# Convolution ahead of the older block's scan, one seam addition per block, and an attention norm computed one stage earlier

**Profile.** One profiled execution on the slowest core, in us unless ns is written; L12 is line 12 of the kernel. 1 busy time (PEld: TensorE's weight loads), 2 busy tenths in 40 slices (PEclk: granted clock), 3 DMA queues, 4 the chain that ended last, 5 costly groups with the idle time before them and its releaser, 6 DMA issues.

```text
span 3601.8 us, 38064 instructions; the slowest of 8 cores (3574.0 to 3601.8 us)
## 1 busy us (share of the span) xinstructions
PE 3434.7 (95%) x15608; PEld 1540.3 (43%) x15608; DVE 1335.3 (37%) x1377; ACT 861.1 (24%) x820; POOL 119.1 (3%) x229
## 2 busy tenths in 40 slices
PE   4899999999999998899999999999999999999993
PEld 1344444444444443344444444444444444444441
DVE  3557775506666676513344220111122200001115
ACT  3445553215555431111211100100110000000100
POOL 0000000000000000000000000000000000000000
PEclk9789999999999999999999999999999999999997
DMA  6334446944444446543466344343356744443332
GB/s 143 59 59 76 77 71 129 208 74 75 69 68 69 71 76 149 103 41 36 64 101 94 36 38 45 39 41 33 35 80 99 116 40 38 40 47 35 39 33 94
DMA packets 65084, 255.39 MB, mean 71 GB/s; under 512 B 7312, under 2 KB 7440, under 8 KB 52496
## 3 DMA queue, kind: packets, MB, share of 16 engines
q0 software_dynamic: 32400, 177.22, 40.5%
q1 hardware_dynamic: 32512, 75.73, 6.7%
HBM read 555.97 MB, written 25.17 MB: 161 GB/s over the span
## 4 chain that ended last, share of the span: by engine, by line
PE 80%; DVE 10%; ACT 3%; issue 3%; DMA 3%; SPq 0%; DVEq 0%; ACTq 0%
PE P L371 78%; DVE cbuf L874 3%; DMA xr<-x 2%; DVE drv L898 2%; DVE drv L894 1%; DVE drv L904 1%; PE P L391 1%; DMA xh<-x 1%; ACT L45 1%; DVE cbuf L884 1%; ACT ebuf L655 0%; ACT dkb L663 0%; ACT gth L687 0%; PE P L435 0%; ACT ebuf L658 0%
## 5 line engine op out<-in xcount | busy, mean ns | idle before, releaser
L371 PE MATMUL P<-ln,wB 128*128 128x512 bf16 x3968 | 893.1, 387 | 0.0
L371 PE MATMUL P<-ln,wD 128*128 128x512 bf16 x3072 | 663.9, 379 | 0.0
L371 PE MATMUL P<-attn,wD 128*128 128x512 bf16 x3072 | 663.5, 379 | 0.0
L371 PE MATMUL P<-fuse,wE 128*128 128x512 bf16 x3072 | 663.4, 379 | 0.0
L371 PEld LDWEIGHTS P<-ln,wB 128*128 128x128 bf16 x3968 | 394.5, 99 | 488.9 <-issue 80.3
L972 DVE SCALAR_TENSOR_TENSOR fuse<-P,usc_s,gtmp 128x1024 bf16<-128x1024 f32 x96 | 123.3, 1284 | 1034.5 <-PE P L371 1034.5
L371 PE MATMUL P<-comb,wC 128*128 128x512 bf16 x2048 | 455.2, 385 | 22.7 <-ACT attn L709 22.7
L371 PEld LDWEIGHTS P<-ln,wD 128*128 128x128 fp8e4 x3072 | 300.6, 98 | 363.8 <-issue 2.3
L371 PEld LDWEIGHTS P<-attn,wD 128*128 128x128 fp8e4 x3072 | 300.6, 98 | 363.1 <-issue 1.1
L371 PEld LDWEIGHTS P<-fuse,wE 128*128 128x128 fp8e4 x3072 | 300.6, 98 | 362.5
L746 ACT ACTIVATE gtmp<-P,gsc_s 128x1024 bf16<-128x1024 f32 x96 | 106.9, 1113 | 895.7 <-PE P L371 895.7
(11 more groups left out here) (85 smaller groups left out, 1412.3 us busy)
## 6 DMA issues: line engine op xcount, KB each, us to landing
wB<-wig POOLq DMA_DIRECT2D x64, 1024.0 KB, 10.2
wD<-wgu POOLq DMA_DIRECT2D x96, 512.0 KB, 8.4
wC<-wo POOLq DMA_DIRECT2D x32, 1024.0 KB, 10.5
wE<-wd POOLq DMA_DIRECT2D x32, 768.0 KB, 10.8
xf<-x SPq DMA_DIRECT2D x32, 512.0 KB, 10.7
xr<-x SPq DMA_DIRECT2D x64, 256.0 KB, 6.1
out<-ost SPq DMA_DIRECT2D x32, 512.0 KB, 5.1
x2scr<-attn SPq DMA_DIRECT2D x32, 256.0 KB, 6.6
```

The lines of the kernel that those rows point to most:

```text
L371: mm = t.matmul(ps[:, sub * TS:(sub + 1) * TS], w[:, w0 + k * 128:w0 + (k + 1) * 128], mov[:, k * TH + sub * TS:k * TH + (sub + 1) * TS], ...
```

**Timings so far.**

| | before |
|---|---|
| time, median of 3 runs | 3583.46 us (3582.66 to 3760.84) |
| profiled execution, its own time | 3603.35 us |
| span of its slowest core (core 1) | 3601.8 us |
| spans of the other cores | 3574.0 to 3598.5 us |
| TensorE busy (PE) | 3434.7 us, 95% |
| VectorE busy (DVE) | 1335.3 us, 37% |
| ScalarE busy (ACT) | 861.1 us, 24% |
| GpSimd busy (POOL) | 119.1 us, 3% |
| `xr<-x` loads, from issue to landing | 6.1 us, 64 times |

**Computes.**

```python
h = layernorm(x)
proj = h @ in_w.T                       # 2048 -> 4096
gate = sigmoid(h @ gate_w.T)            # 2048 -> 4096
conv = silu(conv_b + causal depthwise convolution of proj, 4 taps)
dt = softplus(per head of 64: sum(conv * dt_w) + dt_b)
s_t = exp(-dt * exp(A_log)) * s_{t-1} + dt * Bp * conv      # scan over tokens
x = x + layernorm(((Cp * s + Dp * conv) * gate) @ out_w.T)  # 4096 -> 2048
f = layernorm(x)
fuse = silu((f @ fp8(gw)) * gs) * ((f @ fp8(uw)) * us)      # 2048 -> 6144
x = x + layernorm((fuse @ fp8(dw)) * ds)                    # 6144 -> 2048
```

**Patch.**

- VectorE's order in stage b: conv(a), chain(a-2), conv(a+1), chain(a-1).
- The seam of half 1 is one addition of three numbers per block. Their weighted sums are made for all blocks at once (`edges`) at the start of c(0).
- Squares and sums of `LN_A0` are taken in c(0) as the attention blocks are evicted; its totals stand between the first two in projections of b(1). The squares of `LN_X2_0` follow evictions 2 to 8 of c(1), its totals projection 9.
- The first two gate projections of half 1 go to P2 and P3 one behind the other, with both Tanh behind them.
- The weights of the decay matmul, block-diagonal, are no longer loaded whole (2 MB); 64 columns are loaded and GpSimd spreads them on chip, 16 blocks deep.
- The last four steps of the first two output projections are taken two and two.

```diff
@@ gpsimd_program
+            def dt_weights(h, cc):
+                i = NCC * h + cc
+                if i >= 16:
+                    g.wait_ge(t_dt, i - 15)
+                g.tensor_copy(bass.AP(dtx, (cc % 16) * 128, [[16 * 128, 128], [64, 2], [1, 64]]),
+                              bass.AP(dtc, 2 * cc, [[2 * NCC, 128], [1, 2], [0, 64]])
+                              ).then_inc(g_dtx, 1)
...
-                        g.dma_start(dtwst[:, :], dtw_h).then_inc(dtw_in, 16)
+                        g.dma_start(dtc[:, :], dtw_h).then_inc(dtw_in, 16)
+                        g.wait_ge(dtw_in, 16)
+                        dt_weights(0, 0)
+                        dt_weights(0, 1)
+                    if n >= 2:
+                        dt_weights(h, cc)
@@ tensor_program, dt_mm
-                if i == 0:
-                    t.wait_ge(dtw_in, 16)
-                    t.wait_ge(s_gth, 2)
-                elif cc == 0:
-                    t.wait_ge(v_m, 2)
+                t.wait_ge(g_dtx, i + 1)
+                if cc == 0:
+                    t.wait_ge(s_gth, NCC * h + 2)
                 else:
                     t.wait_ge(s_e, i)
@@ tensor_program, stage_b and stage_c
+            def first_pair():
+                in_mm(1, 0)
+                t.wait_ge(v_m, 2 * (PART[LN_X1] + 1))
+                totals_wide(LN_A0)
+                in_mm(1, 1)
+                t.wait_ge(v_m, 2 * (PART[LN_A0] + 1))
+                gate_mm(1, 0)
+                gate_mm(1, 1)
...
-                    if h == 1 and d == 4:
+                    if h == 1 and d == 9:
                         t.wait_ge(s_gth, 2 * NCC)
                         t.wait_ge(s_e, 2 * NCC)
-                        totals_wide(LN_A0)
-                    if h == 1 and d == 11:
-                        t.wait_ge(v_m, 2 * (PART[LN_A0] + 1))
                         totals_wide(LN_X2_0)
@@ scalar_program
+AFTER_EVICT_0 = ((0, 4), (4, 8), (8, 12), (12, 14), (14, 15), (15, 16))
+AFTER_EVICT_1 = ((0, 2), (2, 5), (5, 7), (7, 10), (10, 12), (12, 15), (15, 16))
...
             def stage_c0():
                     evict(0, d)
                     if d == 6:
                         inv_std_wide(LN_X1, rA)
+                    if d >= 10:
+                        for q in range(*AFTER_EVICT_0[d - 10]):
+                            s.wait_ge(s_ev, q + 1)
+                            square(LN_A0, tok(attn_0, q), q)
 
             def stage_c1():
-                evict(1, 0)
-                evict(1, 1)
-                for q in range(8):
-                    square(LN_A0, tok(attn_0, q), q)
-                evict(1, 2)
-                for q in range(8, NDC):
-                    square(LN_A0, tok(attn_0, q), q)
-                evict(1, 3)
-                evict(1, 4)
-                inv_std_wide(LN_A0, r_b)
-                for d in range(5, NDC):
-                    for q in range(3 * (d - 5), min(NDC, 3 * (d - 4))):
-                        s.wait_ge(v_x2, 4 * (q + 1))
-                        square(LN_X2_0, tok(attn_0, q), q)
+                for d in range(NDC):
                     evict(1, d)
-                    if d == 11:
+                    if 2 <= d <= 8:
+                        for q in range(*AFTER_EVICT_1[d - 2]):
+                            s.wait_ge(v_x2, 4 * (q + 1))
+                            square(LN_X2_0, tok(attn_0, q), q)
+                    if d == 9:
                         inv_std_wide(LN_X2_0, r_b)
@@ vector_program, conv
                 if h == 0:
-                    v.tensor_copy(tails[:, cc * 3:cc * 3 + 3], pj[:, TH - 3:TH]
-                                  ).then_inc(v_cv, 1)
+                    v.tensor_copy(edge, pj[:, TH - 3:TH]).then_inc(v_cv, 1)
                 else:
-                    for k in (2, 1, 0):
-                        sh = 3 - k
-                        v.wait_ge(v_cv, n + 5 - k)
-                        v.scalar_tensor_tensor(
-                            cbuf[:, c0:c0 + sh], tails[:, cc * 3 + k:cc * 3 + 3],
-                            cv(6 + k, cc), cbuf[:, c0:c0 + sh],
-                            ALU.mult, ALU.add).then_inc(v_cv, 1)
+                    v.wait_ge(v_cv, n + 3)
+                    v.tensor_add(cbuf[:, c0:c0 + 3], cbuf[:, c0:c0 + 3], edge
+                                 ).then_inc(v_cv, 1)
@@ vector_program, stages
             def stage_b(h):
                 for a in range(0, NCC, 2):
+                    conv(h, a)
                     if a >= 2:
                         chain(h, a - 2)
-                    conv(h, a)
+                    elif h == 1:
+                        mean_rstd_wide(LN_A0, r_b, mr_b)
+                    conv(h, a + 1)
                     if a >= 2:
                         chain(h, a - 1)
-                    conv(h, a + 1)
...
             def stage_c0():
+                edges()
...
+                for q in range(1, NDC):
+                    v.wait_ge(s_ev, q + 1)
+                    sums(LN_A0, tok(attn_0, 0), tok(attn_0, q), q)
...
             def stage_c1():
-                v.wait_ge(s_ev, NDC)
-                for q in range(1, NDC):
-                    sums(LN_A0, tok(attn_0, 0), tok(attn_0, q), q)
-                mean_rstd_wide(LN_A0, r_b, mr_b)
```

More of the change, by code:

```diff
@@ L56, in build_nc @@
     wd_h = nc.dram_tensor("wd", [NDC, 128, FI], F32, kind="ExternalInput").ap()
-    dtw_h = nc.dram_tensor("dtw", [128, NCC * 128], F32, kind="ExternalInput").ap()
+    dtw_h = nc.dram_tensor("dtw", [128, 2 * NCC], F32, kind="ExternalInput").ap()
     chanv_h = nc.dram_tensor("chanv", [128, 320], F32, kind="ExternalInput").ap()
@@ L107, in build_nc @@
         v_fin = sem("v_fin")
+        g_dtx = sem("g_dtx")
         t_in = sem("t_in")
@@ L113, in build_nc @@
         v_cv = sem("v_cv")
+        v_edge = sem("v_edge")
         s_X = sem("s_X")
@@ L135, in build_nc @@
         CONST = base
-        DTW = CONST + 3584
-        W = DTW + 8192
+        LNB = CONST + 3712
+        W = LNB + 8192
         T = W + 24576
@@ L159, in build_nc @@
         ones_f = at("ones_f", CONST + 3040, 128, F32)
-        dtwst = at("dtwst", DTW, NCC * 128, BF16)
+        dtc = at("dtc", CONST + 3552, 2 * NCC, BF16)
         wB = [at(f"wB{j}", W + 8192 * j, 2 * D, BF16) for j in range(3)]
@@ L206, in build_nc @@
         tmpA = at("tmpA", RC + 20480, 2 * TH, BF16)
[L207 to L210, removed]
+        r_b = at("r_b", LNB, TH, BF16)
+        mr_b = at("mr_b", LNB + 2048, TH, BF16)
+        dtx = at("dtx", LNB + 4096, 16 * 128, BF16)
+        xr = at("xr", LNB + 4096, 2 * TS, F32)
+        x2r = at("x2r", LNB + 4096, 2 * TH, BF16)
         ost_0 = at("ost_0", T, 2 * TH, F32)
@@ L225, in n_cv @@
         def n_cv(h, cc):
-            return 4 * (cc + 1) if h == 0 else 4 * NCC + 6 * (cc + 1)
+            return 4 * (NCC * h + cc + 1)
         def n_win(n):
@@ L435, in dt_mm @@
                     mm = t.matmul(P[3][:, sub * TS:(sub + 1) * TS],
-                                  dtwst[:, cc * 128:(cc + 1) * 128],
+                                  dtx[:, (cc % 16) * 128:(cc % 16 + 1) * 128],
                                   Xb[:, (cc % 4) * TH + sub * TS:(cc % 4) * TH + (sub + 1) * TS],
@@ L452, in gate_mm @@
                 n = ITEM_B[h] + cc
-                if cc >= 1:
+                if cc >= 2:
                     t.wait_ge(s_gth, NCC * h + cc)
-                else:
-                    t.wait_ge(v_m, 2)
-                gemm(P[2], wB[n % 3], D, ln1, 0, NDC, NDC).then_inc(t_gt, 1)
+                gemm(P[3] if cc == 1 else P[2], wB[n % 3], D, ln1, 0, NDC, NDC
+                     ).then_inc(t_gt, 1)
             def stage_b(h):
@@ L462, in stage_b @@
                         dt_mm(h, a - 2)
-                    if h == 0 and a == 0:
-                        head()
+                    if a == 0:
+                        if h == 0:
+                            head()
+                        else:
+                            first_pair()
                         continue
@@ L509, in stage_c @@
                 gemm(P[1], wC[(n + 1) % 3], 0, comb, 0, 28, NCC)
+                t.wait_ge(v_comb, NCC * h + 30)
+                gemm(P[0], wC[n % 3], 0, comb, 28, 30, NCC)
+                gemm(P[1], wC[(n + 1) % 3], 0, comb, 28, 30, NCC)
                 t.wait_ge(v_comb, NCC * h + 32)
-                gemm(P[0], wC[n % 3], 0, comb, 28, 32, NCC).then_inc(t_o, 1)
-                gemm(P[1], wC[(n + 1) % 3], 0, comb, 28, 32, NCC).then_inc(t_o, 1)
+                gemm(P[0], wC[n % 3], 0, comb, 30, 32, NCC).then_inc(t_o, 1)
+                gemm(P[1], wC[(n + 1) % 3], 0, comb, 30, 32, NCC).then_inc(t_o, 1)
                 for d in range(2, NDC):
@@ L685, in tanh @@
                     s.wait_ge(v_comb, i - 3)
-                ps = P[3] if i == 1 else P[2]
+                ps = P[3] if cc == 1 else P[2]
                 s.activation(tok(gth, cc % 4), ps[:, :], AF.Tanh, scale=0.5
@@ L696, in stage_b @@
                         decay(h, a - 1)
+                    elif h == 1:
```

(45 more changed lines are left out.)

**Forecast.** TensorE was taken to bound the kernel, the change acting only where it waits. Terms -26 - 23 + 2 = -47 us, plus a few us from the dropped 2 MB load, gave 3533 us, range 3516 to 3556.

**After the run.** Run time went down by 1.0%.

The changed kernel took 3546.4 us (median) against 3583.1 us (with one run of it more than in the table above), a ratio of 0.9895 with a 95% interval of 0.9872 to 0.9917: 37 us faster. A second set of runs on another occasion gave the same ratio (0.9895, 0.9873 to 0.9917; 3549.6 us against 3586.8 us). The profile after is from that set and from an execution in which cores 0 to 3 were granted a clock of 0.91 and cores 4 to 7 one of 0.985, so it is read on core 7, whose span is 3546.3 us, and the times of the experiments are medians that leave such executions out.

A forecast was written before the change was run, and what follows sets the result against it.

The forecast's parts named there:

- the whole gain: Decay matmul, half 1: conv first leaves one chain in the loop, 30.5 to an estimated 24 us a pair, about -26 us.
- the price of c(1): Half 1's output projection: moving half 0's squares and sums away lets residual blocks start earlier, -23 us.
- waits of 22.7 us that go: Half 1's output projection: TensorE's 5 waits for evictions, 22.7 us, can go.
- 12 us of clock that come back: Stretch of 198 us at granted clock 0.92, explained by idle gaps: up to 12 us come back without them.
- 9 us of wait ahead of the moved totals: Behind projection 9: 16 residual blocks hardly finish before the totals, so 9 us of wait allowed.
- 3 us at the lower clock: Half 1's output projection: 3 us allowed for the lower clock, within the -23 us.
- the forecast had 55: Half 1's output projection: residual blocks start some 55 us earlier once half 0's squares and sums are moved.
- a block every 7 us: Half 1's output projection: residual blocks wait for `xr` (6.69 us idle), so they come every 7 us.
- The new start of b(1): Start of half 1: decay matmul must wait for the Tanh that empties its accumulator, about 2 us cost.
- the totals there: Start of half 1: the totals moved there cost what they saved.
- the 2 MB load: Head of the kernel: the load is gone, gaining a few us.
- The feared slowdown of half 0: Half 0: pairs stretch from 28.5 to 30.5 us (+28), squares stall evictions (+15): 3603 us; slower, chance 0.03.

**Why the prediction was right in its direction and too large by 13 us.**

The forecast was 3533 us, 50 us less than before; measured were 3546 us, 37 us less.

The main cause of the measured gain is b(1), as forecast. Its pairs of blocks went round a loop of VectorE and ScalarE with two scans and two convolutions in it, 30.5 us a pair against 28.5 us of TensorE work, and TensorE waited 26.0 us in 14 pieces for the decay. The forecast was that convolution first would leave one scan in the loop and take all of it away. It did: no such wait is left, and b(1) took 460.9 us where it had taken 482.3, although it took on the norm's totals (3.4 us) and 1.7 us of new waits; with the norm put back into c(1) and the new order kept it took 456.8 us, and the kernel 3552.2 us against 3586.5: 34 of the 37 us are there without the norm's move. The forecast put the whole gain down to the order and named no share for the shorter seam, which these runs separate. With VectorE's old order and the new seam the period was 29.16 us, the waits were 6.5 us and the kernel took 9 us more; with the new order and the old three-step seam there was no wait and no loss (3550.2 against 3549.6 us). The order is sufficient for this wait; the seam without it took away about three quarters.

The step that failed is the price of c(1), the forecast of -23 us. It was made of waits of 22.7 us that go and 12 us of clock that come back, less 9 us of wait ahead of the moved totals and 3 us at the lower clock. Measured on the slowest core on either side (of cores 4 to 7), c(1) became 10.6 us shorter, and 6.1 of those us belong to other terms: 2.7 us are the last piece of the decay's wait, and 3.4 us are the totals that went to b(1). TensorE's waits for evictions and totals did not shrink there: 27.3 us before, 28.2 us after (22.2 ahead of the totals and 6.0 for evictions). Over the four cores they were 23.6 to 27.3 us before and 15.5 to 28.2 us after. So the term that was mis-sized is the 9 us of wait allowed for: it measured 28.2 us on the slowest core, 22.2 of them ahead of the totals.

The mechanism behind that term was right in one half. The squares and sums of half 0's norm did hold back the start of the residual blocks. With them gone the blocks started 64 us earlier, counted from the start of c(1) (20 us behind it in place of 84), where the forecast had 55. But those squares and sums were not what TensorE waited for. In the kernel before ScalarE took them from 1308 to 1347 us on core 1, and TensorE ran through without a wait until 1380 us. Its first wait for an eviction stands behind a square that waited for a residual block, and that block had waited 6.69 us for its part of `x` up to 1380.43 us:

```profile
1381.27 1.06 ACT L623 ACTIVATE sqb<-attn 128x1024 f32<-128x1024 bf16 x1 [12.91 <-DVE attn L946]
1382.24 1.00 ACT L709 ACTIVATE attn<-P 128x1024 bf16<-128x1024 f32 x1
...
1383.38 16.84 PE L371 MATMUL P<-comb,wC 128*128 128x512 bf16 x64 [3.28 <-ACT attn L709]
```

What the residual blocks wait for was mis-sized too. The forecast had a block every 7 us. Measured on core 7, blocks 2 to 15 came every 9.0 us ((1390.5 - 1273.6) / 13); before they had come every 7.7 us on core 1. Their own work is 5.5 us a block. The rest is 38.7 us of waits for `x`, at 7 of these 14 blocks, and one wait of 7.5 us for a square that stands behind an eviction.

The reason is that `x` for the residual is loaded one block ahead only: a block's load is issued when the block before has used the buffer, so whatever it takes beyond the 5.5 us of work is waited for. The chain of waits of the changed kernel from 1299 to 1349 us has 41 of its 50 us in four loads (start, us, what):

```profile
1299.87 10.18 DMA xr<-x
...
1310.90 9.03 DMA xr<-x
...
1326.33 12.21 DMA xr<-x
...
1339.40 9.83 DMA xr<-x
```

With the loads four blocks ahead and all else unchanged, blocks came every 5.5 us, TensorE's waits in c(1) went from 28.2 to under 1 us, c(1) took 225.4 us and the kernel 3517.7 us. So the depth of the loads is the cause of both kinds of wait in c(1) of the changed kernel. For the kernel before it is shown in part only: waits for `xr` stand on its chain too, but it had three residual squares ahead of each eviction, an estimated 3 x 5.5 = 16.5 us of block work against 13.8 us of a projection, and deeper loads without the norm's move were not run. With the norm moved back to c(1) and the new order kept, the kernel took 3552.2 us, 3 to 6 us more than the changed one, and the intervals of the two ratios overlap. That is what the move was worth with loads one block ahead; what it is worth with deeper loads is open.

The Trainium skill, DMA: Bandwidth & Descriptors, Anatomy of one DMA, gives for a DMA issued through GpSimd a fit of 2.0 us plus bytes over 436e3; by it 256 KB would take an estimated 2.6 us. The loads of `x` here are issued by SyncE and run beside 1 MB weight loads, so the fit is not tested by them: in c(1) of the changed kernel they landed after 3.1 us at the quickest, 6.0 us in the median and 12.4 us at the longest. Its Rules for kernel authors say to issue a DMA early and wait on it late; with the loads four blocks ahead this case's trace agrees, with 28 us of waits gone.

The clock: the forecast had up to 12 us back from gaps that go and kept 3 us of loss. Against the pace of the same matmuls in the kernel with the loads ahead, which ran at a granted clock of 1.00, c(1) lost an estimated 9 to 10 us before and 2 to 7.5 us after on cores 4 to 7 (its time less its waits, less the 225.0 us that the same work takes with the loads ahead, and before less 3.4 us for the second totals). So about 5 us came back, while gaps remained.

The smaller terms held. The new start of b(1) cost 0.42 us for the mean and 1.26 us for the Tanh, 1.7 us against 2 forecast; the totals there cost what they had cost in c(1), 3.4 us. On cores 4 to 7 the first projection began at 47.8 to 50.2 us, against 53.0 to 54.6 us before, and on the slowest of them b(1) began 4.9 us earlier; that the 2 MB load is what made the difference was read from the traces and not tried alone. The feared slowdown of half 0 did not come: its pairs stayed at 28.5 us, and c(0) had one new wait, of 0.40 us.

**What to carry to other kernels.**

When TensorE waits a little in every turn, write down the whole ring of the other engines and count how often each piece stands in it: putting the piece that feeds the ring ahead of the piece that only consumes was enough here, and a shortened piece then gained nothing more. When a late chain is moved earlier, first price its own links, above all a load that is issued only when its buffer is used up: what it takes beyond the block's own work is waited for, and the median hides the long ones that make the wait (6.0 us against up to 12.4 here). Moving such a chain gained 3 to 6 us, and deepening its loads behind that move 29 to 32.

**What the runs showed of the hardware.**

- A 256 KB load landed after 6.0 us in the median of c(1), but six loads on the late chain took 9.0 to 12.2 us, and each of the six was issued 0.5 to 4.0 us behind the issue of a 1 MB weight load, at a DMA share of 0.61 in that stage. That the weight loads are the cause was not tried. With four blocks in flight the same stage moved 128 in place of 113 GB/s, so the DMA engines had room; the loads took no less time (7.4 us in the median), but VectorE waited for none of them.

```profile
xr<-x SPq DMA_DIRECT2D x30, 256.0 KB, 6.0
```

- GpSimd's spreading of the decay weights (64 copies of 128x128) added some 71 us of its busy time (189.7 against 119.1 us), while VectorE's operations kept their lengths (4.05, 1.28 and 2.35 us in both kernels) and no wait of TensorE was for it.
- Three dependent operations on one to three numbers cost VectorE 0.87 us, and one addition of three numbers 0.16 us.
